# Attention probabilities transposed by VectorE and a DRAM round trip in place of TensorE, with a pair's attention one iteration later

## The edit

The steps PT go away. For each half of a head VectorE transposes the normalized probabilities in 32x32 blocks from SBUF to SBUF (`block_probs`), SyncE stores the 256 KB to a DRAM scratch tensor and loads them back in four DMAs of 64 KB that place the blocks (`transpose_blocks`), ScalarE copies the high part (`transposed_probs_hi`) and GpSimd makes the low part (`transposed_probs_lo`), whose semaphore `pT_ready` TensorE waits for in `attend`.

An iteration now projects and scores the next pair, while it attends and writes out the pair before. The prologue also does the first pair's second head, the loop runs 14 times, and the epilogue holds the last pair's projections, scores and values, two pairs of attention (A and LA) and two of output (O and LO). The weights wait in a new order (units are named with the pair they belong to), the position bias is loaded after wk, `blocked` shares its space with `rows`, and `pT_f32` with the layernorm weight and the dense bias.

```diff
     HB = B // 2
     assert L == P and D == 4 * P and HB * P == 512
...
-    SECOND_HEAD = [("K", 1, 0), ("Q", 1, 0), ("Q", 1, 1), ("PT", 0, 0), ("PT", 0, 1), ("K", 1, 1)]
-    BODY = (SECOND_HEAD + quarters("A", 0) + quarters("S", 1)
-            + [("Q", 0, 0), ("Q", 0, 1), ("K", 0, 0), ("PT", 1, 0), ("K", 0, 1), ("PT", 1, 1)]
-            + [("A", 1, 0), ("A", 1, 1), ("S", 0, 0), ("S", 0, 1), ("A", 1, 2), ("A", 1, 3),
-               ("S", 0, 2), ("S", 0, 3)]
-            + [("V", j) for j in range(B // 2)] + [("O", b) for b in range(B)])
+                + [("Q", 0, 0), ("Q", 0, 1)] + quarters("S", 0) + [("V", 3)]
+                + [("Q", 1, 0), ("Q", 1, 1), ("K", 1, 0), ("K", 1, 1)] + quarters("S", 1))
+    PROJECTIONS = ([("Q", 0, 0), ("Q", 0, 1), ("K", 0, 0), ("K", 0, 1)] + quarters("A", 0) + quarters("S", 0)
+                   + [("Q", 1, 0), ("Q", 1, 1)] + quarters("A", 1) + [("K", 1, 0), ("K", 1, 1)]
+                   + quarters("S", 1) + [("V", j) for j in range(B // 2)])
+    BODY = PROJECTIONS + [("O", b) for b in range(B)]
...
+    EPILOGUE = (PROJECTIONS + quarters("LA", 0) + [("TF", j) for j in range(C)]
+                + [("O", b) for b in range(6)] + quarters("LA", 1) + [("O", 6), ("O", 7)] + TAIL)
+    PROLOGUE_UNITS = [("TK", 0, 0), ("TV", 0, 0), ("TV", 1, 0), ("TQ", 0, 0), ("TK", 1, 0), ("TQ", 1, 0),
+                      ("TQ", 0, 1), ("TK", 0, 1), ("TV", 0, 1), ("TV", 1, 1)]
+    BODY_UNITS = [("TO", 0, 0), ("TO", 1, 0), ("TQ", 1, 1), ("TK", 1, 1),
+                  ("TQ", 0, 2), ("TK", 0, 2), ("TV", 0, 2), ("TV", 1, 2)]
+    EPILOGUE_UNITS = [("TO", 0, 0), ("TO", 1, 0), ("TQ", 1, 1), ("TK", 1, 1), ("TP", 0, 1), ("TP", 1, 1)]
...
+    blocked_probs = nc.dram_tensor("blocked_probs", [2, 2, P, 512], F32, kind="Internal").ap()
...
+        blocked = rows
+        pT_f32 = sb("pT_f32", [P, 2, 512], F32)
...
         scale_col = sb("scale_col", [P, 1], F32)
         gates = sb("gates", [P, 2], F32)
...
+            def transpose_blocks(pair, s):
+                head = 2 * pair + s
+                for half in range(2):
+                    sp.wait_ge(probs_blocked, 2 * head + half + 1)
+                    sp.dma_start(blocked_probs[s, half], blocked[:, half, :]).then_inc(blocks_stored[half], 16)
+                for half in range(2):
+                    sp.wait_ge(blocks_stored[half], 16 * head + 16)
+                    for j in range(4):
+                        sp.dma_start(
+                            pT_f32[32 * j:32 * (j + 1), half, :].rearrange("p (b i q) -> p b i q", i=4, q=32),
+                            blocked_probs[s, half].rearrange("(i p) (b j q) -> j p b i q", p=32, j=4, q=32)[j]
+                        ).then_inc(pT_landed[half], 16)
...
+            with sp.Fori(0, LOOPS) as i:
+                sp.wait_ge(w_transposed, body_units.first_step + i * len(BODY_UNITS))
                 load_v(i + 2)
+                sp.wait_ge(w_transposed, body_units.done(("TO", 1, 0), i))
                 load_o(i + 1)
+                sp.wait_ge(w_transposed, body_units.done(("TQ", 1, 1), i))
+                load_q(i + 2)
+                sp.wait_ge(w_transposed, body_units.done(("TK", 1, 1), i))
                 load_k(i + 2)
+                load_pos(i + 2)
+                transpose_blocks(i + 1, 0)
+                transpose_blocks(i + 1, 1)
...
+            transpose_blocks(PAIRS - 1, 0)
+            sp.wait_ge(w_transposed, epi_units.done(("TP", 1, 1)))
+            sp.dma_start(raw[:, 6:8, :], x[6:8].rearrange("b p d -> p b d")).then_inc(x_again_landed[2], 16)
+            transpose_blocks(PAIRS - 1, 1)
+            sp.wait_ge(bank_full, epi.done(("TF", C - 1)))
             sp.dma_start(raw[:, 0:4, :], x[0:4].rearrange("b p d -> p b d")).then_inc(x_again_landed[0], 16)
...
+            def transposed_probs_lo(head, half):
+                whole, hi, lo = pT_halves(half)
+                pool.wait_ge(pT_hi_ready, 2 * head + half + 1)
+                nc.gpsimd.tensor_tensor(lo, whole, hi.bitcast(F32), ALU.subtract).then_inc(pT_ready, 1)
...
+            add_bias_and_mask(1, 16, pro.done(("S", 0, 3)))
             normalize_probs(0)
+            weight_lo(pro_units, ("TQ", 0, 1))
+            weight_lo(pro_units, ("TK", 0, 1))
+            transposed_probs_lo(0, 0)
+            transposed_probs_lo(0, 1)
+            add_bias_and_mask(0, 32, pro.done(("S", 1, 3)))
+            normalize_probs(1)
+            weight_lo(pro_units, ("TV", 0, 1))
+            weight_lo(pro_units, ("TV", 1, 1))
...
+                for j in range(B // 2):
+                    attention_lo(("A", 0, j), 2 * i)
+                transposed_probs_lo(2 * i + 1, 0)
+                transposed_probs_lo(2 * i + 1, 1)
+                add_bias_and_mask(1, 16 * i + 32, body.done(("S", 0, 3), i))
                 normalize_probs(2 * i + 2)
+                    attention_lo(("A", 1, j), 2 * i + 1)
+                weight_lo(body_units, ("TQ", 0, 2), i)
+                weight_lo(body_units, ("TK", 0, 2), i)
+                add_bias_and_mask(0, 16 * i + 48, body.done(("S", 1, 3), i))
+                transposed_probs_lo(2 * i + 2, 0)
+                transposed_probs_lo(2 * i + 2, 1)
+                normalize_probs(2 * i + 3)
+                weight_lo(body_units, ("TV", 0, 2), i)
+                weight_lo(body_units, ("TV", 1, 2), i)
...
+            transposed_probs_lo(H - 2, 0)
+            transposed_probs_lo(H - 2, 1)
+            normalize_probs(H - 1)
...
+            def transposed_probs_hi(head, half, last_read):
+                whole, hi, _ = pT_halves(half)
+                if last_read is not None:
+                    act.wait_ge(bank_full, last_read)
+                act.wait_ge(pT_landed[half], 64 * head + 64)
+                nc.scalar.activation(hi, whole, ACT.Copy).then_inc(pT_hi_ready, 1)
...
+            for half in range(2):
+                split_hi(pro, ("K", 1, half))
+            weight_hi(pro_units, ("TQ", 0, 1), pro.done(("Q", 1, 1)))
+            weight_hi(pro_units, ("TK", 0, 1), pro.done(("K", 1, 1)))
+            transposed_probs_hi(0, 0, None)
+            transposed_probs_hi(0, 1, None)
+            exps(1)
+            weight_hi(pro_units, ("TV", 0, 1), pro.done(("V", 3)))
+            weight_hi(pro_units, ("TV", 1, 1), pro.done(("V", 3)))
...
+                split_hi(body, ("K", 0, 0), i)
+                split_hi(body, ("K", 0, 1), i)
+                weight_hi(body_units, ("TK", 1, 1), body.done(("K", 0, 1), i), i)
+                attention(body, "A", 0, i)
+                for half in range(2):
+                    transposed_probs_hi(2 * i + 1, half, body.done(("A", 0, 2 * half + 1), i))
+                split_hi(body, ("Q", 1, 0), i)
+                exps(2 * i + 2, [0])
+                split_hi(body, ("Q", 1, 1), i)
+                exps(2 * i + 2, [1])
+                attention_part(body, ("A", 1, 0), i)
+                attention_part(body, ("A", 1, 1), i)
+                attention_part(body, ("A", 1, 2), i)
+                attention_part(body, ("A", 1, 3), i)
                 split_hi(body, ("K", 1, 0), i)
+                for j in range(B // 2):
+                    attention_hi(body, ("A", 1, j), i)
                 split_hi(body, ("K", 1, 1), i)
+                weight_hi(body_units, ("TQ", 0, 2), body.done(("Q", 1, 1), i), i)
+                weight_hi(body_units, ("TK", 0, 2), body.done(("K", 1, 1), i), i)
+                exps(2 * i + 3, [0])
+                split_hi(body, ("V", 0), i)
+                exps(2 * i + 3, [1])
+                split_hi(body, ("V", 1), i)
+                for half in range(2):
+                    transposed_probs_hi(2 * i + 2, half, body.done(("A", 1, 2 * half + 1), i))
+                split_hi(body, ("V", 2), i)
                 split_hi(body, ("V", 3), i)
...
-            def attend(part, s, j, i):
-                step = ("A", s, j)
-                near = [("PT", s, j // 2)] if part.index[step] - part.index[("PT", s, j // 2)] < BANKS else []
-                pe.wait_ge(evacuated, part.fillable(step, *near, i=i))
+            def attend(part, step, head, i=0):
+                kind, s, j = step
+                pe.wait_ge(evacuated, part.fillable(step, *([("V", j)] if kind == "LA" else []), i=i))
+                pe.wait_ge(pT_ready, 2 * head + j // 2 + 1)
...
                 pe.wait_ge(w_ready, body_units.first_step + i * len(BODY_UNITS))
+                for half in range(2):
+                    project(body, ("Q", 0, half), i)
+                for half in range(2):
+                    project(body, ("K", 0, half), i)
                 for j in range(B // 2):
-                    attend(body, 0, j, i)
+                    attend(body, ("A", 0, j), 2 * i, i)
                 for j in range(B // 2):
+                    scores(body, 0, j, i)
+                pe.wait_ge(w_ready, body_units.done(("TQ", 1, 1), i))
+                for half in range(2):
+                    project(body, ("Q", 1, half), i)
```

(37 more changed lines are left out.)

621 lines of the change are left out of this document (318 added, 303 removed), and 4 rows, old and new, of the table EPILOGUE.

## The computation

```python
x_n = _rmsnorm(_layernorm(x), ln_weight)
h_q = (x_n @ w_q.T).reshape(b, lq, H, DH)
h_k = (ctx @ w_k.T).reshape(b, lk, H, DH)
h_v = (ctx @ w_v.T).reshape(b, lk, H, DH)
score = jnp.einsum('bqhd,bkhd->bhqk', h_q, h_k) + position_bias[None]
score = jax.nn.softmax(jnp.where(m, score, -jnp.inf), axis=-1)
attn = jnp.einsum('bhqk,bkhd->bqhd', jnp.where(m, score, 0.0), h_v)
out = attn.reshape(b, lq, H * DH) @ w_out.T
```

## Baseline

| | |
|---|---|
| median of three runs | 936.88 us (935.39, 936.88, 1286.22) |
| span of the profiled execution | 934.0 us |
| outside of the span, against the median | 2.9 us |
| PE busy | 909.1 us, 97% |
| DVE, ACT, POOL busy | 608.6, 442.9, 406.4 us |
| DMA | 45.94 MB, the queue busy for 26.8% of 16 engines |

### One profiled run, no edit

One profiled execution on the slowest core, in us unless ns is written; L12 is line 12 of the kernel. 1 busy time (PEld: TensorE's weight loads), 2 busy tenths in 40 slices (PEclk: granted clock), 3 DMA queues, 4 the chain that ended last, 5 costly groups with the idle time before them and its releaser, 6 DMA issues.

```text
span 934.0 us, 17541 instructions
## 1 busy us (share of the span) xinstructions
PE 909.1 (97%) x5328; PEld 801.4 (86%) x5328; DVE 608.6 (65%) x1283; ACT 442.9 (47%) x1213; POOL 406.4 (44%) x369
## 2 busy tenths in 40 slices
PE   7799999999999999999999999999999999999788
PEld 5689889898989889898988989898898989898666
DVE  5867575666657566665756666575756666575985
ACT  4556263644636254453626355362636446362542
POOL 1245362634436263543635354453626344362550
PEclk9799999999999999999999999999999999999989
DMA  9450412323050322305041231404123230401102
GB/s 250 77 91 8 69 27 45 51 35 61 0 79 17 49 47 45 51 2 87 6 64 32 45 51 20 70 6 68 27 45 51 34 61 0 80 15 51 62 12 79
DMA packets 278398, 45.94 MB, mean 49 GB/s; under 512 B 269424, under 2 KB 273520, under 8 KB 278384
## 3 DMA queue, kind: packets, MB, share of 16 engines
q1 hardware_dynamic: 278384, 45.77, 26.8%
HBM read 43.65 MB, written 2.10 MB: 49 GB/s over the span
## 4 chain that ended last, share of the span: by engine, by line
PE 90%; DVE 5%; ACT 2%; issue 1%; SPq 1%; DMA 0%; DVEq 0%; ACTq 0%
PE bank L651 74%; PE bank L680 6%; PE bank L681 6%; PE bank L642 3%; DVE acc L1071 1%; SPq L303 1%; DVE acc L1113 0%; DVE weight_f L868 0%; SPq L321 0%; DVE stats L936 0%; DMA raw<-in_L_xattn_w_v 0%; ACT qkT L472 0%; DVE rows L970 0%; DVE qkT L861 0%; DVE xT L861 0%
## 5 line engine op out<-in xcount | busy, mean ns | idle before, releaser
L651 PE MATMUL bank<-ctxT,wkT 128*128 128x512 f32 x768 | 188.2, 394 | 0.0
L651 PE MATMUL bank<-wvT,ctxT 128*128 128x256 f32 x1536 | 187.2, 283 | 0.8 <-POOL wvT L405 0.8
L651 PEld LDWEIGHTS bank<-wvT,ctxT 128*128 128x128 f32 x1536 | 185.5, 192 | 1.2 <-POOL wvT L405 1.2
L651 PE MATMUL bank<-woT,attnT 128*128 128x512 f32 x768 | 178.5, 390 | 2.9 <-POOL attnT L411 2.9
L651 PE MATMUL bank<-xT,wqT 128*128 128x512 f32 x768 | 181.1, 392 | 0.0
L651 PEld LDWEIGHTS bank<-woT,attnT 128*128 128x128 f32 x768 | 143.0, 188 | 32.2 <-issue 2.4
L651 PEld LDWEIGHTS bank<-xT,wqT 128*128 128x128 f32 x768 | 144.1, 189 | 29.4
L651 PEld LDWEIGHTS bank<-ctxT,wkT 128*128 128x128 f32 x768 | 141.7, 188 | 28.4
L861 DVE TENSOR_TENSOR qkT<-bank,qkT 128x512 fp32r<-128x512 f32 x128 | 85.6, 689 | 114.9 <-ACT qkT L472 113.5
L511 ACT ACTIVATE scores_area<-scores_area,neg_max 128x128 f32<-128x128 f32 x256 | 99.9, 391 | 63.1 <-DVE neg_max L890 63.1
L922 DVE TENSOR_TENSOR acc<-bank,acc 128x512 f32<-128x512 f32 x120 | 82.4, 687 | 64.9 <-PE bank L651 64.9
(11 more groups left out here) (74 smaller groups left out, 1257.4 us busy)
## 6 DMA issues: line engine op xcount, KB each, us to landing
raw<-in_L_xattn_w_k SPq DMA_DIRECT2D x64, 128.0 KB, 3.0
raw<-in_L_xattn_w_v SPq DMA_DIRECT2D x64, 128.0 KB, 3.0
raw<-in_L_xattn_w_q SPq DMA_DIRECT2D x64, 128.0 KB, 3.1
raw<-in_L_xattn_w_out SPq DMA_DIRECT2D x128, 64.0 KB, 2.3
acc<-in_x SPq DMA_DIRECT2D x4, 512.0 KB, 5.4
pos<-in_L_xattn_position_bias SPq DMA_DIRECT2D x16, 128.0 KB, 2.1
out<-raw SPq DMA_DIRECT2D x8, 256.0 KB, 2.0
scores_area<-in_ctx SPq DMA_DIRECT2D x4, 256.0 KB, 3.1
```

Source lines behind the costliest of these rows:

```text
L651: last = nc.tensor.matmul(bank, stationary[s], moving[t], start=(m == 0), stop=(m == n - 1))
```

## Timing with the edit

Change in run time: -0.31%.

The changed kernel takes 933.2 us (median of 8 runs, 932.6 to 934.5), the kernel before 936.8 beside it: a ratio of 0.9969, 95% interval 0.9959 to 0.998. It is 0.3% faster, within the 2%; 933 was forecast. One execution of the kernel before took 1286 us in a slow state, and the ratio leaves it out. The profiled execution has a span of 930.8, 0.9 above the forecast's 929.9.

What follows compares the result with a forecast made beforehand. The prediction took TensorE's matmuls as the bound, with no idle time in the loop. Ahead 81.1, 14 iterations 739.5 and behind 109.3 sum to 929.9, with 2.9 around it 933 us; range 917 to 950, 8 in 10 for 914 to 952.

Steps and rivals of the forecast that it cites:

- TensorE's idle time ahead of the loop: Loop's first wait asks for all ten prologue weight units; wv's parts end POOL's line at 79.2, so PE idles 12 us.
- cost of the halved clock there: After that idle time PE starts at a granted clock of 0.5, losing 1.2 or 2.6 us; 1.9 taken.
- iteration without new waits: Loop: the 53.71 us iteration less 1.74 for the removed PT steps, 51.97.
- new waits in it: Second head's third score step waits for K's split, VectorE perhaps late: 0.85 us an iteration, bounded by 0.7 and 1.7.
- behind the loop: From the epilogue's first Q to the span's end: 109.3 us, bounded by 103 and 116.
- held step: Loop, VectorE: the maximum's last small step waits for POOL's running instruction, to 19.2, and for the second half to 22.8.
- list of signs: Expected: 52.8 iteration, third-score-step wait, 10 to 13 us idle before the loop, halved clock; PE waiting for pT would disprove.
- The transposed probabilities' buffer: Loop, the one pT buffer: POOL finishes the second head's halves in time, margin 0.7 to 1.0 us, no wait.
- The trip: Epilogue: stores issued to 45.5, landed 46.9; eight loads issued to 51.0, landed 52.8; 1 MB of x landed 56.2.
- the tail: Epilogue: 7.1 us from first gated addition to F, then F at half clock and 32.1 plus 2.4 to the end.
- The full gain: Rival: PE's matmuls are the bound and all new work lies beside them, giving 909 us; 17%, under 918.
- The round trip: Rival: first head's loads pace the loop beyond 4.9 + 2.2 us of lateness; 10.7 late gives 983; 13% with late POOL.

Runs made afterwards that it cites:

- e7: Kernel after, with the second head's K ahead of its attention steps and the next wq's block transpose and high part behind K's second split: 922.0 us.
- e6: Kernel after, with the bounds on the negated maximum and the sums taken by TENSOR_REDUCE in place of TENSOR_SCALAR: 929.9 us.
- e4: Kernel after without the store of the blocks to DRAM and the loads back, so blocks are only turned in place: 926.5 us.
- e9: Kernel after, with the load of x[6:8] behind the loop issued after the last head's store and loads instead of ahead: 928.9 us.
- e11: Kernel after, with loop-head wait for eight units, second head's K before attention, x[6:8] behind last head's loads, and bounds by TENSOR_REDUCE: 904.6 us.
- e5: Kernel after, with SyncE reading each head's blocks back twice and waiting for both stores ahead of the first load: 965.6 us.

## Looking back

### Why the prediction came out as it did

| term | forecast | profile |
|---|---|---|
| TensorE's idle time ahead of the loop | 12.4 | 12.2 |
| cost of the halved clock there | 1.9 | 1.6 |
| start of the loop | 81.1 | 81.25 |
| iteration without new waits | 51.97 | 51.90 (e7) |
| new waits in it | 0.72 + 0.13 | 0.72 + 0.12 (e7, e6) |
| 14 iterations | 739.5 | 738.4 |
| behind the loop | 109.3 | 111.1 |

The clock's 1.6 is the 79.69 of the first Q against the 81.25 of the loop's start. The 0.72 of the forecast is its 0.62 with 0.1 of restart, the 0.13 what is left of its 0.85.

*Ahead of the loop and in it* the terms held. The mechanism of the held step was read from the earlier trace rows rightly: e6 shows it by an instruction that is not held. The working of the forecast followed VectorE closely: K's first split was to end 28.05 behind the iteration's first Q, 0.45 after TensorE stands ready, and it ends at 28.02 (425.06 + 0.65 against 397.69). So the first score step waits, 0.36, and the third waits again. The forecast's list of signs named only the third step, which fits the kernel without the hold (e6) and not this one.

*The transposed probabilities' buffer* gave no wait in the loop: POOL's second low part ends at 418.06, and TensorE's attention had started at 417.87 on the first half.

*Behind the loop two steps failed*, in opposite directions. The trip was mis-sized: the store at 2.0 (it took 4.31 behind a load of x) and the loads at 4.11 for eight (5.32). Counted from the loop's end the store landed at 49.4, not 46.9, the loads at 56.7, not 52.8, x at 60.5, not 56.2. So TensorE waited for the transposed probabilities, 1.66 and 1.34, which the forecast had named as a sign that it was wrong; e4 and e9 show that this is where the trip costs. The first gated addition came at 71.2 instead of 67.7. Then the tail gave 1.6 back: F was forecast at half clock, as in the earlier trace rows, and ran at a granted clock of 0.93 (897.9 to 901.0). The low clock came ahead of it, 0.59 from 894.3 to 897.9, after 2.1 us of waiting: there six output matmuls took 2.70, where the next six took 1.52. From the first gated addition to F it was 7.1 all the same, as forecast.

*The sums, and luck.* Two sums do not come out as written. Three outputs of 1.37 in place of two of 0.69 are 2.7 more, not 2.4; and the terms of the range give 922 to 954, not 917 to 950 (the result lies in both). The 2.9 around the span is 1.8 in the runs of both kernels (932.62 against 930.8 for the profiled one). So the 933 and the 933.2 agree in part by luck: 3.5 late and 1.6 early behind the loop, 1.1 less in it, and 1.1 too much around the span.

*The rivals.* The full gain did not come, for the reasons given. With four edits e11 comes to 904.6, below the 909 of that rival; some of that may be waits at both ends that the kernel before had as well, which no run separates. The round trip does not decide the loop, but its room was overstated: 4.9 and 2.2 us, of which ScalarE's part is 2.7 (the last load lands near 434.6, by 5.35 of issues and 2.5; ScalarE asks at 437.28). By e5 the room is 5.7, not 7.1, and what ends it is another line: POOL's multiplications, and behind them VectorE's output sums. The store at 6.9 and loads as long as the bound had them, 10.7 late, would by that room have made the kernel slower.

The Trainium skill's factor of 19 ("VectorE: DVE Perf Modes", section "The three transpose paths") is for plain copies with a large innermost stride at the destination, against the DMA's own transpose. The loads here write runs of 128 bytes and VectorE does the transposing inside a block, so the forecast's 156 us a pair took the factor beyond its case, and no run here tests it: 64 KB land after 2.5 us, and leaving the whole trip out gains 7.1 us of 933.

### What to carry to other kernels

When work leaves the busiest engine, look at what that engine did while the others caught up: before, four attention steps stood between the second head's last half of K and its scores, and the new order put K straight in front of them (10 us). Let a wait ask only for what the next step reads (8 us); a counter that covers ten units holds the first step back for the last. A trip through DRAM that is free in a loop can cost at its ends: here nothing ahead of it and 7.1 us behind it, where no other work covers it, so keep other large transfers out of its queue there (4 us).

### What the runs showed of the hardware

- A VectorE instruction of 4 columns can take 1.5 us: beside a POOL instruction TENSOR_SCALAR took 0.89 and 1.52, TENSOR_TENSOR with both inputs in SBUF 0.88 and 1.51, each to POOL's end, TENSOR_REDUCE 0.16. The Trainium skill ("SBUF — State Buffer", section "Who interferes with whom") has VectorE and GpSimd share one pair of SBUF ports, held for a whole instruction, which the first two forms can want and a reduction on trn2 never does; the trace agrees in each number.
- A store of 256 KB took 4.31 us instead of 2.0 right behind a load of 512 KB in the same queue.
- After 12.2 us without work TensorE's granted clock was 0.50 for the first 2.5 us (1.2 GHz) and 0.95 in the next 3.8; e5's 18.2 us of waiting were followed by Q at 8.45 us for 24 matmuls, against 5.60 at full clock.
